# ScalarE's weight copies at the head of a tile, in front of the rounding of x, in a mixture-of-experts block

### Which function is being tuned?

```python
x = x + tanh(g_xattn[0]) * attention(layernorm(x), ctx_512, ctx_512)
# the expert block, on layernorm(x) as (2048, 512)
probs = softmax(x @ router_w.T)
rw, sel = top_k(probs, 8); rw = rw / sum(rw)
def body(acc, (e, wg, wu, wd)):                       # wg, wu: 512 x 192, wd: 192 x 512
    w_e = sum(where(sel == e, rw, 0), axis=-1)
    h = silu(x @ wg) * (x @ wu)
    return acc + h @ wd * w_e[:, None]
x = x + tanh(g_ffn[0]) * acc
```

### Which lines change?

In ScalarE's tile step the two optional weight copies now stand ahead of `rows_hi` and `silu`. No instruction is added or taken away, and the other engines' programs are the same.

```diff
             def tile(i, first_splits=None, last_splits=None):
                 p, other, slot = act.snap(i & 1), act.snap((i + 1) & 1), act.snap(i & 7)
-                rows_hi(i + 2)
-                silu(i + 1, other)
+
                 if first_splits is not None:
                     split_dn_hi(first_splits)
                 if last_splits is not None:
                     split_gu_hi(last_splits)
-
+                rows_hi(i + 2)
+                silu(i + 1, other)
                 act.wait_ge(y_open, i + 1)
                 act.copy(add_idx[:, bass.ds(slot, 1)], tile_tokens[:, bass.ds(i, 1)])
                 act.wait_ge(y_full, i + 1)
```

### What did one profiled run look like?

One profiled execution on the slowest core, in us unless ns is written; L12 is line 12 of the kernel. 1 busy time (PEld: TensorE's weight loads), 2 busy tenths in 40 slices (PEclk: granted clock), 3 DMA queues, 4 the chain that ended last, 5 costly groups with the idle time before them and its releaser, 6 DMA issues.

```text
span 1109.1 us, 27591 instructions
## 1 busy us (share of the span) xinstructions
PE 950.9 (86%) x6044; PEld 771.1 (70%) x6045; DVE 760.1 (69%) x2127; ACT 570.9 (51%) x1249; POOL 595.8 (54%) x569
## 2 busy tenths in 40 slices
PE   4799796988889772179999999999999999999991
PEld 4566564756656442068888888888888888888891
DVE  7777776777767726337767777777777777777761
ACT  4578574766657461125445555554545455445540
POOL 5221344445353446536666666676666666666661
PEclk9799896989888895579999999999999999999996
DMA  3202202020101102338888888888888888888776
GB/s 113 75 1 65 85 2 86 11 74 21 42 24 40 43 21 87 104 102 207 178 198 205 224 198 200 210 193 217 187 213 188 215 200 209 198 197 186 128 127 178
DMA packets 68737, 145.53 MB, mean 131 GB/s; under 512 B 13104, under 2 KB 15664, under 8 KB 68560
## 3 DMA queue, kind: packets, MB, share of 16 engines
q0 software_dynamic: 36928, 79.56, 35.5%
q1 hardware_dynamic: 31760, 65.39, 18.0%
HBM read 96.57 MB, written 52.00 MB: 134 GB/s over the span
## 4 chain that ended last, share of the span: by engine, by line
PE 46%; issue 4%; DVE 3%; DVEq 2%; POOL 2%; ACT 2%; DMA 1%; ACTq 0%; POOLq 0%
PE s_max L867 9%; PE s_max L872 8%; PE s_max L863 7%; PE s_exp L887 6%; PE t_ps L849 5%; PE s_exp L891 5%; PE o_ps L855 3%; PE s_exp L889 3%; POOL places L527 2%; ACT qT L1028 1%; DVE xT_lo L1429 1%; DVE hT_hi L1448 1%; DVEq L1405 1%; DVEq L1415 0%; DMA acc<-q_stage,add_idx 0%
## 5 line engine op out<-in xcount | busy, mean ns | idle before, releaser
L582 POOL DMA_INDIRECT acc<-q_stage,add_idx x144 | 229.0, 1590 | 109.3 <-DMA acc<-q_stage,add_idx 39.4
L579 POOL DMA_INDIRECT probs<-expert_rows,gather_idx x142 | 164.9, 1161 | 105.5 <-issue 84.6
L1037 ACT CAST xT_hi<-t_ps 128x512 fp32r<-128x512 f32 x146 | 85.7, 587 | 196.0 <-PE t_ps L849 196.0
L1154 DVE TENSOR_REDUCE maxima<-s_max 128x2 f32<-128x512 f32 x240 | 156.4, 686 | 43.4 <-PE s_max L678 32.6
L962 ACT ACTIVATE probs<-s_exp 128x512 f32<-128x512 f32 x256 | 144.2, 609 | 64.7 <-PE s_exp L695 63.4
L527 POOL DMA_INDIRECT places<-token_of_row,place x128 | 125.7, 982 | 49.5 <-issue 37.4
L1429 DVE TENSOR_TENSOR xT_lo<-t_ps,xT_hi 128x512 fp32r<-128x512 f32 x146 | 101.0, 692 | 60.4 <-PE s_max L872 41.0
L872 PE MATMUL s_max<-qT,xT_lo 128*128 (+1 forms) x580 | 138.2, 360 | 0.0
L695 PE MATMUL s_exp<-qT,kT 128*128 128x512 f32 x256 | 111.7, 485 | 24.7 <-DMA qT<-maxT 17.0
L867 PE MATMUL s_max<-qT,xT_hi 128*128 (+1 forms) x580 | 129.1, 344 | 3.3
L863 PE MATMUL s_max<-qT,xT_hi 128*128 (+1 forms) x580 | 126.5, 340 | 0.8 <-ACT xT_hi L1037 0.8
(11 more groups left out here) (182 smaller groups left out, 1629.9 us busy)
## 6 DMA issues: line engine op xcount, KB each, us to landing
w_gu<-in_L_ffn_w_gate SPq DMA_DIRECT2D x32, 384.0 KB
w_gu<-in_L_ffn_w_up SPq DMA_DIRECT2D x32, 384.0 KB
w_dn<-in_L_ffn_w_down SPq DMA_DIRECT2D x32, 256.0 KB
w_dn<-in_L_ffn_w_down SPq DMA_DIRECT2D x64, 128.0 KB
expert_rows<-rows_sb SPq DMA_DIRECT2D x8, 544.0 KB, 2.8
x_in<-in_x SPq DMA_DIRECT2D x8, 512.0 KB, 4.9
x_res<-in_x SPq DMA_DIRECT2D x8, 512.0 KB, 4.9
acc<-x SPq DMA_DIRECT2D x8, 512.0 KB, 3.3
```

Of the source, the lines that this page charges most:

```text
L579: pool.indirect_dma_start(xg[slot], None, rows_d, bass.IndirectOffsetOnAxis(tokens.bitcast(U32), 0)).then_inc(x_got[slot], 16)
L582: pool.indirect_dma_start(acc_d, bass.IndirectOffsetOnAxis(tokens.bitcast(U32), 0), y[slot], None, compute_op=ALU.add).then_inc(y_sent[slo ...
L1154: dve.tensor_reduce(maxima[:, c, 4 * j + 2 * i:4 * j + 2 * i + 2], banks[u % len(banks)][:, :].rearrange("p (a s) -> p a s", a=2), AX.X, A ...
```

### How fast was the old version?

| | |
|---|---|
| time, median of three | 1108.8 us |
| profiled execution: its time / span | 1110.89 us / 1109.1 us |
| PE busy | 950.9 us (86%) |
| DVE busy | 760.1 us (69%) |
| ACT busy | 570.9 us (51%) |
| POOL busy | 595.8 us (54%) |
| 600 to 800 us: PE busy, DVE, ACT | 198.38, 148.41, 102.67 us |
| granted TensorE clock, whole span / 600 to 800 us | 0.920 / 1.00 |

### Faster or slower?

The edit saved 0.51% of the run time.

The changed kernel takes 1103.85 us (median of 11 runs, 1101.48 to 1106.65) against 1110.2 us for the kernel before in the same sessions (11 runs, 1107.43 to 1111.18). The ratio is 0.9949, 95% interval 0.9938 to 0.9961: 0.4 to 0.6% faster, 6.35 us by the medians.

A forecast was written before the change was run, and what follows sets the result against it. TensorE sets the expert stage's pace, fed by VectorE, whose wait was taken as on the path. Removing 9.0 us of wait, less 1 us taken back, gives 1108.8 - 8 = 1100.8 us, range 1096 to 1107.5 us.

The forecast's parts named there:

- the wait is on the path: Expert boundary: VectorE's late subtraction (0.34 us) delays x's remainder in the next tile, leaving TensorE's loader idle 0.42 us.
- 0.35 us vanish at 26 boundaries, 9.0 us: Expert boundaries: VectorE's wait for ScalarE's gate/up copy disappears, 0.35 us each in 26 waits, -9.0 us.
- the copy overhangs ScalarE's idle time by 0.20 us: Before ScalarE rounds x: the 1.48 us gate/up copy exceeds the average idle time of 1.28 us by 0.20 us.
- free up to 0.31 us: After the rounding of x: SiLU and VectorE's remainder wait for TensorE 0.31 us longer, so that much lateness is free.
- 1 us taken back for worse cases: Gain reduced by 1 us for boundaries where the gate/up copy overhangs by more than 0.31 us.
- the move of the down copy is neutral: Down copy before the next rounding of x: fits in 2.70 us, nothing waits for it now, no gain or loss.
- The slower outcome that was named: Expert boundaries: copy starts late, delays rounding x by 1.48 us; 0.82 us remain at 30, +25 us, 1133 us; slower 0.09.
- The weights were there: Gate/up copy at its new place: its weights were asked for an expert earlier and should have arrived.

### Why was the prediction right, and which terms were off?

The main cause. Behind the SiLU of an expert's last tile, ScalarE's 1.48 us copy of gate/up weights kept VectorE waiting 0.35 us (9.0 us in 26 waits), and VectorE's next results were what TensorE waited for in the next tile. With the copy in ScalarE's idle time ahead of the rounding of x this wait is gone. Counting a step from one tile's rounding of h on VectorE to the next tile's, the usual step of an expert's last tile takes 4.08 us instead of 4.35 in the traces, 8.1 us over 30 boundaries. With this copy alone moved the kernel took 1104.98 us against 1109.56 (ratio 0.9955, 0.9939 to 0.9971), the whole gain within the interval; with the down copy alone moved it took 1110.1 us, none of it. With the wait made 0.41 us longer by a filler copy in the old order, the step grew by 0.41 us.

Point by point:

- That the wait is on the path held. When it was lengthened, the step followed one for one. When it went, TensorE's loader, which starts 0.1 us after VectorE's remainder of x is done, stood idle 0.35 instead of 0.42 us in the following tile of one boundary.
- That 0.35 us vanish at 26 boundaries, 9.0 us, was off in both factors, too much time at too few boundaries: the usual step lost 0.27 to 0.28 us at all 30, 8.1 to 8.4 us. Without any wait the subtraction still begins 0.06 us after the products ahead of it end; the 0.35 us had this gap in them. At the 4 boundaries without a wait VectorE was late for another reason, told below.
- That the copy overhangs ScalarE's idle time by 0.20 us, free up to 0.31 us, with 1 us taken back for worse cases: no rounding of x was late at all. The copy ended at most 0.12 us after TensorE's transposes, and the rounding of x started 0.04 us after them at every boundary, as before, at 21 of 30 while the copy was still ending: two instructions that follow each other on ScalarE overlap by some 0.1 us in the profile, and the forecast added them up end to end. ScalarE's wait for TensorE in front of the SiLU is 51.4 us in both traces. So the 1 us was taken back for a thing that did not happen. That lateness there is free has some support: with the down copy alone moved, x was rounded 0.2 us late at 29 of 31 boundaries and the usual step of an expert's first tile stayed 4.56 us.
- That the move of the down copy is neutral held: ratio 1.0001 (0.9980 to 1.0022) by itself.
- A rival not in the forecast, that ScalarE's freed time behind the SiLU brings the gain through an earlier copy-out of y, fell: with that time filled by 1.5 us of idle copies the kernel still took 1105.55 us, the last step 4.07 us.
- What the forecast did not have at all is the give-back. Steps that run over their usual length cost 4.9 us before and 8.9 us after, by one profiled execution each. Most of that are steps in which VectorE's sequencer reads a table entry from SBUF into a register 0.4 to 1.4 us after an indirect add instruction of GpSimd: 0.3 us becomes up to 1.05 us. With the adds left out it falls to about 1 us in both orders, and the new order's stage, from the first tile's step to the last, is 8.4 us shorter, where with adds it was 3.8 us shorter (593.66 to 589.83).
- A part of the give-back belongs to the change: the wait had hidden held loads. In the kernel before, a load of 0.6 us in a last step cost at most 0.04 us, as VectorE would have waited anyway; in the changed kernel such loads cost all they take above 0.31 us, 2.4 us in the last steps against 0.4 before. Of these 2.4 us the old wait, which left 0.28 us at each boundary, would have hidden 1.7 by my estimate. Most of the rest came in the first steps, 2.8 us against 0.5, and no run explains their part. The three kernels with the gate/up copy ahead had 6.2 to 8.9 us in all, the two with it in its old place and no filler 4.9 and 4.1 us, the longer wait 1.1 us; how much the first steps' part varies from one execution to the next is not settled.

The slower outcome that was named, the copy starting so late that x is rounded 1.48 us late, did not come: at all 30 boundaries the copy starts 0.48 us after the copy-out of y in front of it began, before that one has ended. The weights were there.

So 8.0 us were forecast, from 1108.8 us, and 6.35 us measured between the medians, from 1110.2 us. That the forecast 8.0 us meets the 8.1 us at the boundaries is luck in part, as 26 for 30, 0.35 for 0.27 us and the 1 us of lateness that did not come cancel. In the two profiled executions the spans differ by 6.1 us: 8.1 us gained at the boundaries, about 4 us given back, and 2.1 us from ahead of the stage, where nothing was changed; over eight profiled executions the stage's start varied by 3.9 us. How much of the 6.35 us between the medians lies ahead of the stage is not settled.

### What carries over to other kernels?

A wait of a third of a microsecond can be on the path though the two engines are busy only 51 and 69% of the span: here it was worth 0.27 of its 0.35 us, as the waiting engine then ran without a pause up to what TensorE needed. Follow a wait to the next idle gap before calling it hidden. Here the copy could go into the idle time ahead of a wait on TensorE, and 0.2 us of lateness behind it cost nothing, as the next consumer was waiting for something else. A wait also hides what comes late ahead of it; when it goes, that lateness shows. A gain at one point shifts all engines against each other, so compare the steps one by one: medians of each kind show the gain, the outliers what came or went with the shift.

### What did the runs show of the hardware that I had not expected?

VectorE's register load from SBUF takes 0.306 us in the median of the kernel before, and up to 1.07 us when it starts about 0.4 to 1.4 us after GpSimd's indirect add instruction has ended; GpSimd's own register loads are held in the same way, up to 1.04 us. With the adds left out none between the first and the last step is over 0.35 us, with gathers still running. The Trainium skill, page "DMA: Bandwidth & Descriptors", section "Latency and other measured facts", names a floor of about 600 ns for `tensor_load`; if it is the same operation, 0.306 us measured here decides.

GpSimd's own instructions stretch when they meet VectorE's subtractions of weights. Timeline of the changed kernel:

```profile
739.80 0.98 POOL L579 DMA_INDIRECT probs<-expert_rows,gather_idx  x1 [0.79 <-issue]
...
741.84 1.58 POOL L582 DMA_INDIRECT acc<-q_stage,add_idx  x1 [1.06 <-issue]
...
745.56 0.96 DVE L1415 TENSOR_TENSOR qT<-w_gu,qT  x1
...
745.72 2.26 POOL L582 DMA_INDIRECT acc<-q_stage,add_idx  x1 [0.30 <-issue]
...
747.91 1.22 DVE L1421 TENSOR_TENSOR kT<-w_dn,kT  x1
...
748.28 1.70 POOL L579 DMA_INDIRECT probs<-expert_rows,gather_idx  x1 [0.30 <-issue]
```

An add that starts 0.16 us into the 0.96 us subtraction takes 2.26 us instead of 1.58, a gather that starts 0.37 us into the 1.22 us subtraction 1.70 us instead of 0.98, while the subtractions keep their length. It is so throughout: in the changed kernel 52 of the 55 adds and gathers of the stage that start under such a subtraction are stretched, in the kernel before all 35, and of the others none. GpSimd's 9.4 us of added busy time are in these two kinds, 5.9 us in the adds and 3.5 us in the gathers. The Trainium skill, page "SBUF — State Buffer", section "Who interferes with whom", says that a VectorE instruction with two inputs in SBUF contends with a GpSimd instruction that reads SBUF, and that whichever comes second waits. The trace agrees for GpSimd as the second. For VectorE as the second it does not: 50 subtractions of the changed kernel began while an add or gather was running, and all but one kept their length to within 0.005 us. Only in four cases, where both began within 0.013 us of each other, did a subtraction take longer, by 0.03 to 0.05 us. The measurement decides here.
